# Attention scores of two heads in the row halves of TensorE's array, and the MoE down projection as one fp32 product

## The edit

Scores: there is no stacking any more. The high and low parts are written straight to their place with both heads in it, head 0 on partitions 0 to 63 and head 1 on 64 to 127. A query tile's scores are taken for both heads together, three products (high x high, low x high, high x low) of 64 rows for each head and half of the keys, the two heads' products issued in turn. They start when the exponentials of both heads of the tile before are done. VectorE copies one of the four fills of transposes of each query tile, ScalarE the other three. Stages A and C are issued at other units, and the last `w2` of a block goes over to the block after the next. Down projection of the mixture: one float32 product of `w2e` and `hx`, without high and low parts, and one stage behind instead of two. The order of work on VectorE and ScalarE is written anew for this.

```diff
-A_T, A_QKV = 5, 7
+A_T, A_QKV = 6, 8
 A_AT = {A_T: 0, A_T + 1: 1, **{A_QKV + i: 2 + i for i in range(A_FILLS - 2)}}
 
-C_ORDER = [("wo", 0, 0, 1), ("wo", 1, 0, 3), ("tx", 0, 0, 4), ("w1", 0, 0, 5),
-           ("w1", 0, 1, 6), ("w1", 0, 2, 7), ("w1", 0, 3, 8), ("tx", 1, 0, 9), ("w2", 0, 0, 10),
-           ("w1", 1, 0, 11), ("w1", 1, 1, 12), ("w1", 1, 2, 13), ("w1", 1, 3, 14), ("w2", 1, 0, 15)]
-C_LATE = [("w2", 0, 0), ("w2", 1, 0)]
+C_ORDER = [("wo", 0, 0, 1), ("wo", 1, 0, 3), ("tx", 0, 0, 5), ("w1", 0, 0, 6),
+           ("w1", 0, 1, 7), ("w1", 0, 2, 8), ("w1", 0, 3, 9), ("w2", 0, 0, 10), ("tx", 1, 0, 11),
+           ("w1", 1, 0, 12), ("w1", 1, 1, 13), ("w1", 1, 2, 14), ("w1", 1, 3, 15), ("w2", 1, 0, 16)]
...
+DVE_FILLS = {t_fill(n, 2 * t + 1, 1) for n in range(BLOCKS) for t in range(TILES)}
+BY_DVE = [0]
+for _k in range(BLOCK_FILLS * BLOCKS):
+    BY_DVE.append(BY_DVE[-1] + (_k in DVE_FILLS))
...
+        def qk_part(par, i, low):
+
+            return qst[par][1 - i // 2][:, low, i % 2 * HALF:(i % 2 + 1) * HALF]
+
+        def read_fill(eng, k):
+
+            if k >= 0:
+                if k in DVE_FILLS:
+                    eng.wait_ge(pt_drained, BY_DVE[k + 1])
+                else:
+                    eng.wait_ge(pv_drained, k + 1 - BY_DVE[k + 1])
...
-            def stack(n, par, i):
-
-                cols = slice(i % 2 * HALF, (i % 2 + 1) * HALF)
-                sp.wait_ge(lo_done, QK * n + i + 1)
-                after(sp, scores_ready, UNITS * (n - 1))
-                for h in range(HEADS):
-                    for low in range(2):
-                        src, to = parts[i % 2][h * DH:(h + 1) * DH], slice(low * DH, (low + 1) * DH)
-                        if i < 2:
-                            src, dst = src[:, low, :], kst[par][h][to, cols]
-                        else:
-                            dst = qst[par][h][to, :, cols]
-                        sp.dma_start(dst.bitcast(F32), src.bitcast(F32)).then_inc(stacked[i % 2], 16)
...
-            def scores(n, par, u):
-
-                h, qt, unit = u % HEADS, u // HEADS, UNITS * n + u
-                if u == 0:
-                    pe.wait_ge(stacked[0], stacked_by(n + 1, 0))
-                    pe.wait_ge(stacked[1], stacked_by(n, 2))
-                if u == UNITS // 2:
-                    pe.wait_ge(stacked[1], stacked_by(n + 1, 0))
-
-                for low in range(2):
-                    for kh in range(2):
-                        last = nc.tensor.matmul(sc[h][:, kh * HALF:(kh + 1) * HALF], qst[par][h][:, low, qt * P:(qt + 1) * P],
-                                                kst[par][h][:, kh * HALF:(kh + 1) * HALF], start=low == 0, stop=low == 1)
-                last.then_inc(scores_ready, 1)
+            def scores(n, par, t):
+
+                if t == 0:
+                    pe.wait_ge(lo_done, QK * n + 3)
+                if t == TILES // 2:
+                    pe.wait_ge(lo_done, QK * (n + 1))
+                after(pe, exp_done, UNITS * n + HEADS * t)
+                for kh in range(2):
+                    for ql, kl in ((0, 0), (1, 0), (0, 1)):
+                        for h in range(HEADS):
+                            rows = slice(h * DH, (h + 1) * DH)
+                            last = nc.tensor.matmul(sc[h][:, kh * HALF:(kh + 1) * HALF], qst[par][0][rows, ql, t * P:(t + 1) * P],
+                                                    qst[par][1][rows, kl, kh * HALF:(kh + 1) * HALF],
+                                                    start=(ql, kl) == (0, 0), stop=kl == 1)
+                            if kh == 1 and kl == 1:
+                                last.then_inc(scores_ready, 1)
...
-                    if u + 2 < UNITS:
-                        scores(n, par, u + 2)
-                    elif has_a:
-                        scores(n + 1, 1 - par, u + 2 - UNITS)
+                    if u % 2 == 0 and u + 2 < UNITS:
+                        scores(n, par, u // 2 + 1)
+                    elif u % 2 == 0 and has_a:
+                        scores(n + 1, 1 - par, 0)
+                    if u >= 2 and u % 2 == 0:
+                        attend(n, par, u // 2 - 1)
+                    elif u == 0 and has_c:
+                        attend(n - 1, 1 - par, TILES - 1)
                     if has_a and u in A_AT:
                         stage_a(n + 1, A_AT[u])
                     elif not has_a and u in PREP_AT:
                         prepare(0, 0, PREP_AT[u])
-                    items = [(k, half, c) for k, half, c, at in C_ORDER if at == u] if has_c else []
-                    early = [i for i in items[:1] if i not in C_LATE]
-                    for item in early:
-                        stage_c(n - 1, *item)
-                    if u >= 2 and u % 2 == 0:
-                        attend(n, par, u // 2 - 1)
-                    elif u == 0 and has_c:
-                        attend(n - 1, 1 - par, TILES - 1)
-                    for item in items[len(early):]:
-                        stage_c(n - 1, *item)
+                    if u == 0 and n >= 2:
+                        stage_c(n - 2, "w2", 1, 0)
+                    for k, half, c, at in C_ORDER:
+                        if has_c and at == u:
+                            stage_c(n - 1, k, half, c)
...
             def down(e):
 
                 g, p, s = e // STAGES, e % STAGES, e % 3
-                if e == 0:
-                    pe.wait_ge(w2_split, 1)
                 if p == 0:
-                    pe.wait_ge(pv_drained, o_fill(BLOCKS - 1, TILES - 1) + 1)
+                    read_fill(pe, o_fill(BLOCKS - 1, TILES - 1))
                     after(pe, yt_done, g)
-                hi, lo = (w2hi[:, p, :], w2lo[:, p, :]) if p < PAIRS else (w2shi, w2slo)
-                pe.wait_ge(hxhi_done, e + 1)
-                nc.tensor.matmul(ybank[:], hi, hxhi[s], start=p == 0, stop=False)
-                nc.tensor.matmul(ybank[:], lo, hxhi[s], start=False, stop=False)
-                pe.wait_ge(hxlo_done, e + 1)
-                nc.tensor.matmul(ybank[:], hi, hxlo[s], start=False, stop=p == PAIRS).then_inc(down_done, 1)
+                if p < PAIRS:
+                    pe.wait_ge(hx_done, PAIRS * g + p + 1)
+                else:
+                    pe.wait_ge(gu_done, e + 1)
+                nc.tensor.matmul(ybank[:], w2e[:, p, :] if p < PAIRS else w2s[:], hx[s], start=p == 0,
+                                 stop=p == PAIRS).then_inc(down_done, 1)
...
             def round_hi(n, i):
 
                 act.wait_ge(proj_drained, A_FILLS * n + 3 + i)
-                after(act, stacked[i % 2], stacked_by(n, i))
-                nc.scalar.copy(parts[i % 2][:, 0, :], qkf[i % 2][:]).then_inc(hi_done, 1)
+                after(act, scores_ready, UNITS * (n - 1))
+                nc.scalar.copy(qk_part(n % 2, i, 0), qkf[i % 2][:]).then_inc(hi_done, 1)
...
+                    if u % 2 == 0:
+                        copy_probs(n, u, 1)
+                        if u > 0:
+                            evacuate(n, u - 1, has_a, has_c)
+                        elif n > 1:
+                            mlp_item(n - 2, "w1", 1, CHUNKS - 1)
                     if has_a and 0 <= u - A_QKV - 1 < QK:
                         round_hi(n + 1, u - A_QKV - 1)
-                    copy_probs(n, u, 1)
-                    if has_a and u in (A_T, A_T + 1):
-                        norm1(n + 1, u - A_T)
-                    if not has_a and u in PREP_AT:
-                        prepare(0, 0, PREP_AT[u])
-                    if has_c:
-                        for kind, half, c, at in C_ORDER:
-                            if at == u:
-                                mlp_item(n - 1, kind, half, c)
+                    if u + 2 < UNITS:
+                        exps(n, par, u + 2)
+                    elif has_a:
+                        exps(n + 1, 1 - par, u + 2 - UNITS)
+                    if u % 2 == 0:
+                        if u > 0:
+                            copy_attention(n, u // 2 - 1)
+                        elif has_c:
+                            copy_attention(n - 1, TILES - 1)
+                        evacuate(n, u, has_a, has_c)
...
-            def hx_high(e):
-
-                g, p, s = e // STAGES, e % STAGES, e % 3
-                if p < PAIRS:
-                    act.wait_ge(hx_done, PAIRS * g + p + 1)
-                else:
-                    act.wait_ge(gu_done, e + 1)
-                after(act, down_done, e - 2)
-                nc.scalar.copy(hxhi[s], hx[s]).then_inc(hxhi_done, 1)
...
+            def copy_probs(n, t):
+
+                k = t_fill(n, 2 * t + 1, 1)
+                dve.wait_ge(pv_filled, k + 1)
+                nc.vector.tensor_copy(ptile(n, t)[:, 1, 4:8, :],
+                                      pvbank(k)[:].rearrange("p (k c) -> p k c", c=P)).then_inc(pt_drained, 1)
...
-                nc.vector.tensor_tensor(parts[i % 2][:, 1, :], qkf[i % 2][:], parts[i % 2][:, 0, :].bitcast(F32), ALU.subtract).then_inc(lo_done, 1)
```

(153 more changed lines are left out.)

143 lines of the change are left out of this document (29 added, 114 removed).

## The computation

```python
def _layer(x, ...):
    xl = _ln(x, ln1_g, ln1_b)
    q, k, v = (xl @ wq + bq), (xl @ wk + bk), (xl @ wv + bv)        # to (b, s, 2, 64)
    q, k = rotary(q) / sqrt(64), rotary(k)
    probs = softmax(einsum('bqhd,bkhd->bhqk', q, k), axis=-1)
    x = x + einsum('bhqk,bkhd->bqhd', probs, v) @ wo
    hid = _ln(x, ln2_g, ln2_b) @ w1 + b1
    return x + (hid * sigmoid(1.702 * hid)) @ w2

x = _layernorm(x + two_layers(x))
# mixture of experts, all experts computed for all tokens, weighted by comb
for e in experts:
    y = y + comb[:, e] * ((silu(x @ w13_gate[e].T) * (x @ w13_up[e].T)) @ w2[e].T)
y = y + shared_expert(x)
out = _layernorm(x + y)
```

## Baseline

| | before |
|---|---|
| median of three runs | 807.33 us |
| profiled execution's own time | 807.13 us |
| span of the profile | 805.3 us |
| TensorE matmuls busy | 740.0 us (92%) |
| VectorE busy | 539.0 us (67%) |
| ScalarE busy | 542.5 us (67%) |
| GpSimd busy | 167.2 us (21%) |
| granted TensorE clock, mean | 0.99 |
| the chain that ended last | TensorE 62%, VectorE 18%, ScalarE 8%, issue 7%, DMA 2% |

### Its profile

One profiled execution on the slowest core, in us unless ns is written; L12 is line 12 of the kernel. 1 busy time (PEld: TensorE's weight loads), 2 busy tenths in 40 slices (PEclk: granted clock), 3 DMA queues, 4 the chain that ended last, 5 costly groups with the idle time before them and its releaser, 6 DMA issues.

```text
span 805.3 us, 15415 instructions
## 1 busy us (share of the span) xinstructions
PE 740.0 (92%) x5736; PEld 604.8 (75%) x5736; DVE 539.0 (67%) x1315; ACT 542.5 (67%) x1038; POOL 167.2 (21%) x208
## 2 busy tenths in 40 slices
PE   4499999999999999999999999989989998989895
PEld 2377778877887887788788778778757876777774
DVE  4466676487467649656764965766587767787675
ACT  2476687779758777875877787587556745665553
POOL 1010110010011001001100100010344446656464
PEclk9799999999999999999999999999999999999998
DMA  4906003301500420240042026000000000000000
GB/s 127 284 14 153 6 1 81 78 1 35 138 2 2 99 60 4 54 106 27 2 108 50 2 53 184 1 14 15 14 2 1 26 1 27 27 14 1 14 14 27
DMA packets 19882, 37.60 MB, mean 47 GB/s; under 512 B 3040, under 2 KB 3680, under 8 KB 19680
## 3 DMA queue, kind: packets, MB, share of 16 engines
q1 hardware_dynamic: 19808, 36.61, 17.5%
HBM read 9.34 MB, written 2.10 MB: 14 GB/s over the span
## 4 chain that ended last, share of the span: by engine, by line
PE 62%; DVE 18%; ACT 8%; issue 7%; DMA 2%; POOL 1%; SPq 1%; DVEq 0%; ACTq 0%; POOLq 0%
PE sc L324 10%; PE mcb L407 7%; PE sc L478 7%; PE ob L347 7%; PE tb L336 6%; PE ob L336 5%; PE tb L347 4%; PE mcb L401 4%; DVE x L816 3%; PE mab L368 3%; DVE pt L947 2%; ACT prob L583 2%; DVE nmax L760 2%; DVE pt L954 1%; PE mab L372 1%
## 5 line engine op out<-in xcount | busy, mean ns | idle before, releaser
L760 DVE TENSOR_REDUCE nmax<-sc 128x1 f32<-128x1024 f32 x128 | 156.4, 1222 | 137.5 <-PE sc L324 137.3
L324 PE MATMUL sc<-kst,qst 128*128 128x512 f32 x512 | 151.3, 418 | 10.3 <-DMA qst<-parts 10.3
L583 ACT ACTIVATE prob<-sc,nmax 128x1024 f32<-128x1024 f32 x128 | 144.4, 1128 | 17.1 <-DVE nmax L760 17.1
L575 ACT COPY pt<-ob 128x512 f32<-128x512 f32 x128 | 76.2, 595 | 55.6 <-PE ob L336 55.4
L324 PEld LDWEIGHTS sc<-kst,qst 128*128 128x128 f32 x512 | 87.9, 192 | 22.1 <-DMA qst<-parts 10.5
L1205 POOL TENSOR_SCALAR ve<-mv 128x4 f32<-128x4 f32 x32 | 10.1, 317 | 450.9 <-DVE mv L829 380.8
L575 ACT COPY pt<-tb 128x512 f32<-128x512 f32 x128 | 75.8, 592 | 16.7 <-PE tb L336 16.7
L336 PE MATMUL tb<-ident,prob 128*128 128x128 f32 x512 | 80.0, 279 | 3.4 <-ACT prob L583 2.2
L336 PE MATMUL ob<-ident,prob 128*128 128x128 f32 x512 | 79.0, 277 | 3.5 <-ACT att L589 2.6
L478 PE MATMUL sc<-kst,qst 128*128 128x512 f32 x256 | 80.1, 394 | 0.0
L1236 POOL TENSOR_TENSOR qst<-pt,qst 128x512 fp32r<-128x512 f32 x47 | 61.8, 1315 | 77.8 <-ACT qst L725 77.5
(11 more groups left out here) (153 smaller groups left out, 1329.8 us busy)
## 6 DMA issues: line engine op xcount, KB each, us to landing
qst<-parts SPq DMA_DIRECT2D x64, 256.0 KB, 4.7
kst<-parts SPq DMA_DIRECT2D x64, 128.0 KB, 2.3
xn<-x_in SPq DMA_DIRECT2D x8, 256.0 KB, 2.7
out<-pt SPq DMA_DIRECT2D x8, 256.0 KB, 2.0
x<-x_in SPq DMA_DIRECT2D x3, 512.0 KB, 5.9
cw<-c_w SPq DMA_DIRECT2D x2, 515.0 KB, 5.1
tab<-tables SPq DMA_DIRECT2D x1, 1024.0 KB, 8.1
tab<-moe_w SPq DMA_DIRECT2D x2, 512.0 KB, 5.6
```

Source lines behind the costliest of these rows:

```text
L324: last = nc.tensor.matmul(sc[h][:, kh * HALF:(kh + 1) * HALF], qst[par][h][:, low, qt * P:(qt + 1) * P], kst[par][h][:, kh * HALF:(kh + 1) ...
L575: nc.scalar.copy(ptile(n, u // HEADS)[:, h, 4 * fill:4 * fill + 4, :], pvbank(k)[:].rearrange("p (k c) -> p k c", c=P)).then_inc(pv_draine ...
L583: nc.scalar.activation(prob[h][:], sc[h][:], ACT.Exp, bias=nmax[:, u % 4:u % 4 + 1], accum_out=rowsum[:, par, u:u + 1]).then_inc(exp_done, 1)
L760: nc.vector.tensor_reduce(nmax[:, u % 4:u % 4 + 1], sc[h][:], AX.X, ALU.max, negate=True).then_inc(max_done, 1)
```

## Expected

TensorE was taken to bound the attention blocks. From 807 us: scores -29, new waits +4, start -8, mixture of experts +6, its end -2, giving 778; small waits removed made it 777 us, range 766 to 793 us.

## Measured

Run time went up by 6.4%.

The changed kernel takes 859.82 us (median of 4 runs, 857.64 to 861.58) against 807.69 us (median of 4 runs) for the kernel before. The ratio is 1.0643, with a 95% interval of 1.0616 to 1.0671.

A forecast was written before the change was run, and what follows sets the result against it.

The forecast's parts named there:

- VectorE and ScalarE have room for that, but I take off 4 us for new waits: Attention blocks: both engines can absorb jointly refilled score banks and 64 more VectorE copies; new waits cost 4 us.
- The wait that the prediction had named: Attention blocks: with both heads' banks refilled together, scores wait for both exponentials; 4 us taken off for new waits.
- The overlap of the row halves: Attention scores: fp32r products of 64 rows overlap between row halves, so twelve cost six, 1.38 us.
- The strongest case against: Attention scores: half-row products don't overlap, twelve cost 2.76 us instead of 1.84, kernel near 862 us; slower overall given 0.07.
- The gain in the scores: Attention blocks: a query tile's scores fall from 1.84 to 1.38 us on TensorE; 64 tiles give back 29 us.
- The start: Start of the kernel: TensorE's 10.3 us wait for the stacking DMAs goes; 8 us counted as gained.
- The mixture of experts: Down projection: float32 product 0.86 us against 0.69 us, 12 us if TensorE bounds; 6 us counted lost, 2 us gained at end.
- The copies on VectorE: Attention blocks: 64 more copies of about 0.6 us each on VectorE, 67% busy, which has room for them.

## Afterwards

### Why the prediction was wrong

It forecast 777 us, with 9 chances in 10 for faster. The kernel took 859.82 us against 807.69 us.

**The main cause.** The new order of VectorE's and ScalarE's lists asks for work before its input is there, and everything behind it waits, TensorE at the end. In the attention blocks TensorE is idle for 69.9 us instead of 19.1 us. Two places in the lists were found.

The first is shown in the changed kernel itself. VectorE's reads of the bank of the projections stand behind the activation's product of the MLP, and that waits 65.7 us for ScalarE, against 5.5 us before. With those reads put first, and nothing else changed, the kernel takes 826.45 us: 33.4 of the 52.1 us are gone. The same order put into the kernel before costs nothing (808.1 us), so it does harm only together with something else in the changed kernel; the rows point to VectorE's wait for ScalarE. Where that wait comes from was not settled: in a variant where ScalarE hardly waits for maxima any more (5.3 us) it is still 54.6 us. The new list of ScalarE, which empties the MLP's bank of an odd step only in the next even step, would explain it, but no run tested that.

The second is the time between a query tile's scores and the exponential of its first head. Both heads' scores are issued together, and ScalarE's list asks for head 0's exponential in the same step. ScalarE stands still until VectorE has the maximum: 107.5 us in 64 waits, against 17.1 us before, and its copies stand behind it. From the end of the maximum to the start of the exponential head 0 had 2.44 us (median) before, and has 0.03 us now. Two pairs of runs show that this is costly. With that step taken away in ScalarE's list alone, for both heads, the kernel before takes 876.82 us instead of 808.25 us. In a variant of the changed kernel that issues each head's scores at its own unit (with two of the three products, and the reads first) the exponentials one step later are worth 893.48 - 824.16 = 69.3 us, and TensorE goes back to 69.6 of 70 us busy. That variant keeps the new units of the projections and the MLP, VectorE's copies and the float32 product, so none of these holds TensorE up by itself. How much the step costs the changed kernel, which lacks it for head 0 alone, is not isolated: the run that took it from head 0 alone in the kernel before (864.54 us) brought a second cost with it, and no run gave it back with the heads paired. With the reads put first the changed kernel still lacks the step (117.8 us of waits for maxima), and is 18.8 us above the kernel before.

**The step that failed: "VectorE and ScalarE have room for that, but I take off 4 us for new waits".** The new waits came to 50.8 us of TensorE's time instead of 4 us. The attention blocks took 593.7 us instead of 534.7 us, 59.0 us more where 25 us less was forecast. Busy shares of 67% say that there is room for more work, not for later work. The wait that the prediction had named, scores that wait for both exponentials, hardly came: 0.2 us in all. It had not asked what was issued between scores and exponential in each list, which ScalarE's lists in the two kernels show (`exps(n, par, u + 1)` became `exps(n, par, u + 2)`), nor what VectorE's reads of the projection bank now stand behind.

**What was not regained.** No run that keeps the two heads paired came below 826.45 us. With the maxima put first as well the kernel took 831.5 us, and with exponentials still earlier 907.35 us.

**The overlap of the row halves: right.** Twelve products of 64 rows take 1.60 us where eight of 128 took 2.00 us (four in 1.00 us). The strongest case against, that they would not overlap and the time would be near 862 us, comes within 3 us of the measured time by chance: its mechanism is refuted by the trace.

**The gain in the scores: the right kind, mis-sized.** The sum had 0.46 us a tile (1.84 - 1.38), 29 us in all, with eight products at the 0.23 us each that the mixture of experts shows. In the blocks the products alone gave 2.00 - 1.60 = 0.40 us. But transposes ahead of half-row scores take 0.53 us instead of 0.36 us once in a tile, and the second unit's transposes, which had scores behind them with 0.36 us, now have other work behind them and take 0.44 us. That leaves 0.40 - 0.17 - 0.08 = 0.15 us a tile, about 10 us in all, as an estimate. With no more waits than before, the sum would have been 807.7 - 10 - 9.5 + 2.4 = 791 us, and not 777 us; this too is an estimate.

**The start: right.** 8 us were counted, and the first exponential begins 9.5 us earlier.

**The mixture of experts: right.** The float32 down projection costs the 0.86 us that the projections had shown. 6 us were counted as lost and 2 us as gained at the end; the stretch from the last exponential on is longer by 2.4 us, where the sum had 4 us.

**The copies on VectorE: right as small.** With all copies back on ScalarE the kernel takes 858.33 us. With VectorE's reads put first TensorE still waits 11.6 us for them, and what they cost there was not tested.

**The clock: a part.** The prediction had no term for it. In the blocks the mean granted clock was 1.00 before and 0.98 in the changed kernel, between the two levels of 2.4 and 1.2 GHz. That is at most (1 - 0.98) x 593.7 = 12 us of full clock lost there, against none before, and it is part of the 8.2 us by which TensorE was busy longer; how much of them was not isolated. The means over the whole span (0.990 and 0.982) hide this, as the kernel before was at a lower clock outside the blocks, with a mean of 0.84 up to its first exponential.

### What to carry to other kernels

When each engine runs a list in order, read a change for the distance between producer and consumer, counted in steps of each list, and not only for the work that it adds or removes. An instruction that is asked for in the step in which its input is made stops everything behind it; a busy share of 67% does not protect from that. How long an engine waits is not what the kernel loses: here ScalarE's wait for maxima grew from 107.5 to 117.8 us while the kernel got 33.4 us faster. What counts is how long the engine that bounds the stretch stands idle. Two buffers that are refilled together are one buffer for this purpose: what the pairing saves on one engine has to be weighed against the step of slack that it takes.

### What the runs showed of the hardware

- fp32r products of 64 rows and 512 columns in the two row halves take 1.60 us for twelve, 0.27 us a pair, where a single one of 128 rows takes 0.23 us in the mixture of experts and 0.25 us in the blocks (four in 1.00 us). Without a partner four take 1.12 us, 0.28 us each.
- Full-height transposes with half-row scores behind them hold TensorE 0.17 us longer (0.53 against 0.36 us). The same 0.53 us stands in the changed kernel and in the variant without pairs.
- The same instructions for ScalarE in another order moved a kernel by 68.6 us (808.25 to 876.82 us).
